# Where the values chunks stand in a head of cross attention, and when ScalarE copies them

### What does this kernel compute?

```python
kv_input = jnp.concatenate([x, lat], axis=1)       # 154 + 1024 keys
kv = kv_input @ Wkv
k, v = jnp.split(kv, 2, axis=-1)
dots = jnp.einsum('bhid,bhjd->bhij', q, k) * scale
attn = jax.nn.softmax(dots, axis=-1)
out = jnp.einsum('bhij,bhjd->bhid', attn, v)
...
x = x + attention(ctx, layernorm(x)) @ Wout
x = x + ffn(layernorm(x))
```

### Which lines change?

Both values chunks of a head go to place 0 of steps 6 and 7 (they were in place 3 of step 5 and place 1 of step 7); a "first" chunk of each of those steps goes from place 0 to place 1. ScalarE makes the high half of a values chunk ahead of both exponentials of the step, where it made it between them or after them. The "z" chunk goes from step 6, place 1, to step 5, place 3, and ScalarE's copy of it from the end of step 6 to the end of step 5.

```diff
@@ STEPS
     ("tail", "tail", "tail", ""),
-    ("", "turn", "first", "v"),
-    ("first", "", "first", ""),
-    ("first", "v", "", ""),
+    ("", "turn", "first", ""),
+    ("v", "first", "first", ""),
+    ("v", "first", "", ""),
     ("first", "first", "first", ""),
     ("first", "", "first", ""),
 ]
@@
 NORMALISED_BESIDE = (1, 4)
 TURNED_BESIDE = (2, 3, 12, 13)
-Z_PLACE = (6, 1)
+Z_PLACE = (5, 3)
 Z_NORM_STEP = 4
@@ ScalarE's head(h)
                 for j in range(JT):
                     of, jj = tile_ahead(h, j)
+
+                    for chunk in BESIDE[h][j]:
+                        if chunk and chunk[0] == "v":
+                            value_high(chunk)
                     if of < HEADS:
                         exponent(of, jj)
-                    early, late = [[c for c in BESIDE[h][j][at:at + 2] if c and c[0] == "v"] for at in (0, 2)]
-                    for chunk in early:
-                        value_high(chunk)
-                    if of < HEADS:
                         high_half(of, jj)
-
-                    for chunk in late:
-                        value_high(chunk)
                     if gated_beside(h) and j == NORM_STEP:
```

### What did one profiled run look like?

How to read it: one execution, slowest core, us unless ns; L and a number is a source line. 1 busy time by engine, 2 the same in 40 slices (tenths; PEclk the granted TensorE clock), 3 DMA queues, 4 the chain that set the end, 5 groups by cost and what they waited for, 6 DMA issues and landing times. The chain is left out here.

```text
span 2081.6 us, 63335 instructions
## 1 busy us (share of the span) xinstructions
PE 1981.8 (95%) x25468; PEld 1357.5 (65%) x25468; DVE 1518.9 (73%) x2951; ACT 1526.2 (73%) x2006; POOL 1442.0 (69%) x818
## 2 busy tenths in 40 slices
PE   4999999999999999999999999999999998599997
PEld 1566666667666666676666666776666666467775
DVE  8777777776777777777877777777777774745554
ACT  3688888885887887858888888678888886156664
POOL 3688888883888888838888888568888886023332
PEclk8999999999999999999999999999999999799999
DMA  5222222223222222223222222222222221371110
GB/s 190 52 64 56 56 63 63 56 50 90 60 56 56 56 55 56 59 66 76 63 59 55 56 56 55 59 65 65 61 56 55 56 55 32 98 308 39 43 48 25
DMA packets 129585, 140.02 MB, mean 67 GB/s; under 512 B 45569, under 2 KB 94389, under 8 KB 128149
## 3 DMA queue, kind: packets, MB, share of 16 engines
q1 hardware_dynamic: 125557, 126.58, 23.5%
q0 software_dynamic: 3744, 9.39, 1.5%
HBM read 55.15 MB, written 26.15 MB: 39 GB/s over the span
## 5 line engine op out<-in xcount | busy, mean ns | idle before, releaser
L783 POOL TENSOR_TENSOR probs_split<-probs,probs_split 128x1024 f16<-128x1024 f32 x576 | 1220.9, 2132 | 256.3 <-ACT probs_split L890 247.3
L883 ACT ACTIVATE probs<-score 128x1024 f32<-128x1024 f32 (+1 forms) x640 | 655.5, 1024 | 303.6 <-PE score L1240 295.5
L1077 DVE TENSOR_REDUCE max_parts<-aux 128x1 f32<-128x512 f32 x1024 | 683.0, 688 | 80.2 <-PE aux L1240 72.4
L890 ACT ACTIVATE probs_split<-score 128x1024 f16<-128x1024 f32 (+1 forms) x640 | 653.9, 1022 | 0.0
L1352 PE MATMUL acc<-values,probs_split 128*128 128x65 f16 x5120 | 554.4, 192 | 6.6 <-POOL probs_split L783 6.5
L1357 PE MATMUL acc<-values,probs_split 128*128 128x64 f16 x4608 | 518.6, 194 | 0.0
L1356 PE MATMUL acc<-values,probs_split 128*128 128x65 f16 x4608 | 518.6, 193 | 0.0
L1352 PEld LDWEIGHTS acc<-values,probs_split 128*128 128x128 f16 x5120 | 463.3, 98 | 66.8 <-POOL probs_split L783 10.2
L1240 PE MATMUL score<-q_max,k_low 65*128 65x512 f16 (+1 forms) x1280 | 486.9, 380 | 0.0
L1240 PE MATMUL score<-q_both,k_high 128*128 128x512 f16 (+1 forms) x1280 | 484.3, 378 | 0.4 <-ACT probs_split L890 0.3
L1240 PE MATMUL aux<-k_high,q_both 128*128 128x512 f16 (+1 forms) x1536 | 458.5, 333 | 19.6 <-DVE max_parts L1077 7.7
(11 more groups left out here) (182 smaller groups left out, 2219.9 us busy)
## 6 DMA issues: line engine op xcount, KB each, us to landing
k_high<-raw SPq DMA_DIRECT2D x128, 147.2 KB, 2.5
q_both<-raw SPq DMA_DIRECT2D x128, 128.0 KB, 2.5
piece_in<-in_L_ffn_W SPq DMA_DIRECT2D x64, 256.0 KB, 3.2
halves<-piece_out SPq DMA_DIRECT2D x128, 128.0 KB, 2.4
k_low<-raw SPq DMA_DIRECT2D x64, 147.2 KB, 2.4
q_max<-raw SPq DMA_DIRECT2D x64, 128.0 KB, 2.5
w<-halves SPq DMA_DIRECT2D x16, 512.0 KB, 7.0
w<-halves SPq DMA_DIRECT2D x8, 1024.0 KB, 10.3
```

The source lines that it names most:

```text
L783: nc.gpsimd.tensor_tensor(out=low[0:r, :], in0=prob(h, j)[0:r, :], in1=high[0:r, :], op=ALU.subtract)\
L883: nc.scalar.activation(prob(h, j)[0:r, :], score[j % 2][0:r, :], ACT.Exp, scale=SCALE)\
L890: nc.scalar.activation(halves(h, j)[0][0:r, :], score[j % 2][0:r, :], ACT.Exp, scale=SCALE)\
L1077: nc.vector.tensor_reduce(max_parts[g % 2][:, t, c:c + 1], bank[:, :], AX.X, ALU.max)\
```

### How long did it take before?

| | |
|---|---|
| measured | 2083.45 us median of 3 (2082.84 to 2086.55) |
| profiled execution, span | 2081.6 us |
| PE busy | 1981.8 us (95%) |
| ACT busy | 1526.2 us (73%) |
| DVE busy | 1518.9 us (73%) |
| POOL busy | 1442.0 us (69%) |
| stretch 400 to 900 us | PE 494.47 of 500, ACT 395.55, DVE 383.73, POOL 394.09; granted clock 1.00 |

### Faster or slower?

New time over old: 1.0065, so slower.

The kernel became slower: 2098.62 us, the median of five runs (2096.81 to 2101.24), against 2083.73 us for the kernel before beside it; ratio 1.0065, 95% interval 1.0054 to 1.0076. The profiled execution spans 2096.6 us in place of 2081.6.

What follows compares the result with a forecast made beforehand. TensorE bounds the 64 heads; idle time before chunks waiting for PSUM banks can be won. Gains of 5 to 9, 4 to 6 and up to 4 us, less 2 to 5, net about 9: 2075 us (2063 to 2086).

Steps and rivals of the forecast that it cites:

- the prediction's sum: Crowded heads 5 to 9 us, transpositions 4 to 6, plain heads up to 4, less new waits 2 to 5; net about 9.
- the new wait: TensorE before the next user of the values chunk's bank: some 0.4 us for wide chunks, 0.1 to 0.2 for narrow.
- The 0.52 us: TensorE's idle time in a crowded head, as ScalarE reached step 5's values chunk only after its two exponentials.
- The way to the other side: New wait paid in full in 32 even heads (13 us), partly in odd (3 us); about 2090 us; slower had 0.12.

### Why was the prediction wrong?

The prediction was 2075 us with a range of 2063 to 2086 and 68% for faster; the kernel before took 2083.73 us and the changed one 2098.62 us, ratio 1.0065. What the change does is this: the first values chunk of a head used to have 1.28 us of other matmuls between it and the next user of its PSUM bank, and now has 0.8 us (two score matmuls, one maxima chunk, half of the weighing), while ScalarE's copy and VectorE's subtraction of a wide chunk take 1.24 us. Even heads have wide chunks (three tiles), odd ones narrow ones (two). The wait that comes of it in the even heads is the main cause: 7.3 us of the 11.8 us that the heads became longer. Times within a head are counted from VectorE's copy of the turned maxima in step 5, the mark.

In terms of the prediction's sum, over the 62 heads from first mark to last: the 24 heads that also carry the gate's chunks (the crowded ones) were to gain 5 to 9 us and lost 3.3; the twelve with a transposition were to gain 4 to 6 and lost 4.7; the plain ones were to gain up to 4 and lost 3.8. The new waits that nothing takes back were put at 2 to 5 us; the 31 even heads alone came out 7.3 us longer.

- **Main cause, foreseen and then discounted.** The prediction had the new wait at 0.4 us for wide chunks, and it measured 0.41 (from 3.20 to 3.61 us behind the mark in a plain even head). It was then written off for the plain heads as "largely taken back" at step 8, from one row in which TensorE waits 0.35 us there for a maximum behind VectorE's subtraction for the last tile (the tile split). That row is of an odd head, whose values chunks are narrow. In plain odd heads the reading held: the step 6 chunk came 0.17 us later (2.86 and 3.03 us behind the mark), the step 8 chunk 0.09 us sooner (6.87 and 6.78). In even heads, where the wide chunks are, step 7 is longer: TensorE waited only some 0.07 us for VectorE at step 8 before the change (at 7.10 us behind the mark), and there is nothing to take the wait back from. The step 8 chunk moved to 7.46, and the plain even heads became 0.34 us longer (median of 13). With the values tiles shared out so that the chunk of step 6 is narrow in every head, and the transposed rows copied late, the even heads came out 0.88 us over a kernel before with the same shares, in place of 7.71 us; the whole took 2085.87 us against 2085.8 (ratio 1.0001), where with wide chunks it had stood at 1.0026, and the same shares on the kernel before gave 0.9996.
- **Second cause, not seen.** The transposition of the next batch's rows was booked as a plain gain, twelve times 0.3 to 0.6 us. In the six even heads 0.3 us each came (0.05 us over the kernel before where a plain even head is 0.34 over). In the six odd ones the earlier copy let GpSimd's subtraction of these rows start 0.04 us ahead of VectorE's tile split, which then took 2.20 us instead of 1.22, and each head became 0.73 us longer. With ScalarE's copy put back by one step, and nothing else, the split took 1.22 us again and the six heads were 0.17 us shorter each than before; the kernel took 2090.98 us, ratio 1.0026. Of the 0.89 us that this gave each head, 0.63 were TensorE's wait at step 8 behind the stretched split, and 0.26 had another reason: at step 6 the early copy also held up ScalarE's copy of the values chunk, and with it the chunk that waits for that bank (3.74 us behind the mark, 3.48 with the copy put back). Even so the odd ones gained only about 0.1 us by the transposition, as plain odd heads were 0.09 us shorter too. The prediction followed the transposition on TensorE, VectorE and ScalarE and stopped ahead of the engine that reads it last; nor did it ask what ScalarE's earlier copy stands in front of.
- **The gain of the crowded heads was mis-sized, and had the wrong sign.** The 0.52 us that the prediction wanted to win back, at 0.2 to 0.4 us in each of 24 heads, was read in a head that both serves the gate and normalises rows on ScalarE. There are two such heads in the run, and the profile before said as much: beside the transpositions, matmuls waited for the values' low halves in 4 places only, 2.9 us in all. In an ordinary even crowded head the step 6 chunk stood at 3.41 us behind the mark, 0.21 us behind that of a plain one, which bounds the prize; after the change it stands at 3.61 as in the plain ones, and the head became 0.2 us longer. The odd ones stayed. Nor was the wait of 0.52 us won in the head in which it was read. The prediction had the copy fall into time in which ScalarE waits anyway, but there ScalarE was normalising, and the copy came behind that. The wait grew to 0.99 us, and this head and the other one of its kind became 0.49 us longer each:

```profile
618.91 0.61 ACT L866 ACTIVATE att_cols<-att_cols,shift,rstd 128x256 f32<-128x256 f32 x1
619.40 0.50 ACT L899 ACTIVATE values<-aux 128x384 f16<-128x384 f32 x1
...
620.62 0.39 PE L1237 MATMUL aux<-k_high,q_both 128*128 128x512 f16 x1 [0.99 <-DVE values L1070]
```

- **The way to the other side was named, but its size was less than half of what came.** The sentence on the strongest rival had the wide chunk's wait paid in full in 32 heads, 13 us, and came to 2090 us, 6.5 us over the kernel before; 14.9 were measured. Its wait was too large (7.3 us in the even heads). It came out low because it kept the transpositions' gain and half of that of the crowded heads, and because it lacked the clash of VectorE and GpSimd.
- **Of that rival, one part was no cause:** the later score tile of step 7. With only the step 7 values chunk and its copy moved the kernel took 2082.01 us, ratio 0.9983 (0.9973 to 0.9993); with only the step 6 chunk, its copy and the transposition moved 2100.99 us, ratio 1.0071.

Open is what remains beside the heads: of the 15.0 us between the two profiles 3.2 lie ahead of the first mark and behind the last, 1.7 and 1.5. The kernel with only the step 7 chunk moved was fast and also had 1.5 us ahead of the first mark, so that part isn't put down to the change.

### What carries over to other kernels?

Where a buffer passes through two engines before it comes free, count the work that the producer has left before it needs it again, and do so for each size of the buffer and each kind of round; slack read in a round with small pieces says nothing for one with large ones. A wait that the sum has found may be written off only against a wait seen later in the same round. And when an operation moves, follow it to its last reader: here ScalarE's earlier copy set GpSimd and VectorE on the same moment. Look too at what it now stands in front of on its own engine: the same copy held up another one behind it by 0.26 us.

### What did the runs show of the hardware?

VectorE's subtraction of two SBUF tensors (32 rows of 1024) took 1.22 us when it started ahead of GpSimd's, 2.20 us when it started 0.04 us behind one of 1.16 us; GpSimd's took 1.67 us in the first order. In both orders the one that came second paid for the overlap: of the twelve heads with this pair, the six odd ones had the split at 2.18 to 2.20 us after the change, the six even ones at 1.85 to 1.86, and all at 1.22 us before it and with ScalarE's copy put back. The Trainium skill, "SBUF — State Buffer", section "SBUF: two separate sides", describes the shared port pair as an exclusive lock held for a whole instruction; in the second order the two were over 2.24 us after GpSimd had begun (597.96 less 595.72), 0.14 us less than the 2.38 us that the durations of each when it came first, 1.16 and 1.22 us, add up to.

A maxima chunk taken out ahead of a time that VectorE sets (from step 6) gained nothing in a plain odd head, and the same chunk put in behind it (at step 9) cost 0.40 us: the step 8 chunk stood at 6.76 us behind the mark in place of 6.77, and the head took 24.78 us in place of 24.38. Order alone made a difference of 0.38 points, some 8 us, between two kernels with the same chunks (ratios 1.0103 and 1.0065).
